# The row of softmax maxima by a 32x32 block turn and four small DMAs, in place of matmuls and a ScalarE copy

## The chip, the cores and the metric

One Trainium2 chip, all 8 NeuronCores, one program. Each core takes half of the query rows of one of four sequences: core c has sequence c // 2, and of its 1024 rows those with parity c % 2, so 512 rows. Cores exchange nothing. The metric is device time in microseconds (us) of the slowest core; the median of three runs is quoted beside the profiled execution's own time.

## The reference

A transformer layer in fp32: layer norm, attention with 16 heads of 64, residual, then layer norm, a gated feed-forward of width 384, layer norm and residual again. The attention is what matters here:

```
q, k, v = x @ wq, x @ wk, x @ wv              # 16 heads of 64, 1024 rows
scores  = q @ k.T / 8, masked causally
weights = softmax(scores)                     # row maximum subtracted
heads   = weights @ v
```

## The kernel before

Names: PE is TensorE, DVE is VectorE, ACT is ScalarE, POOL is GpSimd, SP is SyncE. fp32 operands are split into a high and a low fp16 part, and products are added up from two or three fp16 products.

**What one head does.** A core has 4 blocks of 128 query rows and 8 tiles of 128 keys, cut causally into 5 slots of up to 512 columns (SLOTS, L53). For each head:

- *s* items (max_scores, L599): scores with queries on the partitions, 5 banks of 512 columns, computed only for their row maxima. DVE reduces each bank (row_max, L960, the reduce at L968), combines partial maxima (L976) and writes neg_max, 128 queries by 4 blocks, as minus the maximum over 64 in fp16 (L980).
- *m* item (L563 to L569): four matmuls with one column of neg_max as the weights and the 128x128 identity as the moving side turn the maxima into a row of 512 in a PSUM bank, on partition 64. ACT copies that row (L808, 1x512) into partition 64 of qs, the stacked query operand.
- *st* items (scores, L626): the scores again, now with keys on the partitions, one item for each slot. The key operand holds 64 in row 64, so the row of maxima is subtracted inside the matmul of L645/L646. The first st item of a head waits for the row (L634) and for the low part of the queries (L636).
- ACT takes the exponential of each slot (L822) into p_f and rounds it to p_hi (L831); POOL, or in some slots DVE, subtracts to get p_lo (L1161, L993).
- *pv* items (values, L650): weights times values (L680, L681, L684); DVE normalises (L1001, L1005).
- Every two heads (a pair u): *k*, *q* and *v* items project the next pairs, ACT and DVE split the result into high and low parts, and SP copies the parts into place.

**Order.** One list, ITEMS (schedule(), L180), written out by hand, sets the order of work on PE, ACT and POOL, and DVE follows nearly the same list. Each engine runs its share in that order and waits on semaphores. In a slot (h, j) the list has: the st item, one or two s items that run 8 slots ahead (S_LEAD), a projection, the m item of head h + 1 in slot (h, 3) (M_LEAD), a pv item of head h - 1. So the maxima of head h are complete on DVE in slot (h-1, 1), are turned on PE in slot (h-1, 3), and are first used in slot (h, 0).

**SP's queue.** For each pair u from 1 to 7 SP issues ten SBUF-to-SBUF DMAs in this order (L477 to L513): two keys_high (L486) when k_hi of pair u is made in slot (2u-3, 1); queries_high of the even head (L494, L496); keys_low of the even head (L490); queries_high and keys_low of the odd head; the two low parts of the queries (L513). SP works in order: a wait or an issue holds up all that stands behind it. The s items of head 2u begin in slot (2u-2, 2) and need keys_high, keys_low and queries_high of that head.

The heart of the m item and of the wait for it:

```
for c, i in enumerate(MAX_ORDER):                                   # L567, PE
    last = mm(bank[HEAD:HEAD + 1, i * P:(i + 1) * P], neg_max[:, u % 2, c:c + 1], ident16[:, :], ...)
nc.scalar.copy(qs[(u // 2) % K_BUFS][u % 2][HEAD:HEAD + 1, 3, :],   # L808, ACT
               misc_bank(n)[HEAD:HEAD + 1, :]).then_inc(misc_hi, 1)
pe.wait_ge(misc_hi, misc_at("m", h, 0) + 1)                         # L634, PE, before st of slot (h, 0)
```

Of the kernel before, what the change touches and what calls it, by code (L numbers as in the profile page):

```python
# [28 lines left out]
P = 128  # L29
# [54 lines left out]
NM = len(MAX_BANKS)  # L84
FIRST_DIAGONAL = 2
assert NM == NS
MAX_ORDER = [3, 2, 0, 1]

# [31 lines left out]
K_BUFS = 3  # L122
# [57 lines left out]
def schedule():  # L180

    at = beside()
    items, c = list(START), 2 * NM
    for n in range(NS, (HEADS - 1) * NS):
        h, j = divmod(n, NS)
        items.append(("st", h, j))
        for _ in range(2):
            if c < min(n + 1 + S_LEAD, HEADS * NM):
                items.append(("s", *divmod(c, NM)))
                c += 1  # L190
        if (h, j) in at:
            items.append(("misc", *at[h, j]))
        if (n + M_LEAD) % NS == 0:
            items.append(("misc", "m", (n + M_LEAD) // NS, 0))
        if h >= 1 and j >= 1:
            items.append(("pv", h - 1, j - 1))
        if (h, j - 2) in at and at[h, j - 2][0] == "o":
            items.append(("y", at[h, j - 2][1], 0))
    return items + END
# [20 lines left out]
def build(nc, xk, xo, wq, wk, wv, wo, wg, wu, wd, ident_in, aux_q, aux_k, key_cols, key_ones, out):  # L220
# [8 lines left out]
    def sem(name):  # L229
        return ctx.enter_context(nc.semaphore(name))  # L230

    with ctx:
# [35 lines left out]
        p_hi = sb("p_hi", [P, 2, CHUNKS_P, GROUP], F16)  # L268
        p_lo = sb("p_lo", [P, 2, CHUNKS_P, GROUP], F16)
        part_max = sb("part_max", [P, 2, 6], F32)  # L270
        neg_max = sb("neg_max", [P, 2, BLOCKS], F16)
        recip = sb("recip", [P, 2, BLOCKS], F32)
        o_n = sb("o_n", [P, 2, BLOCKS, P], F32)
        oT_hi = sb("oT_hi", [P, 2, ROWS], F16)
# [46 lines left out]
        def o_blocks(h, i0, i1):  # L321
# [13 lines left out]
        k_stacked = [[sem(f"k_stacked{b}{h}") for h in range(2)] for b in range(K_BUFS)]  # L335
        q_lo_stacked = [[sem(f"q_lo_stacked{b}{h}") for h in range(2)] for b in range(K_BUFS)]
        q_stacked = [[sem(f"q_stacked{b}{h}") for h in range(2)] for b in range(K_BUFS)]
        out_done = sem("out_done")

        const_made, ident16_made, ones_made = (  # L340
# [9 lines left out]
        xn_done = sem("xn_done")  # L350

        misc_filled, misc_hi, misc_lo = sem("misc_filled"), sem("misc_hi"), sem("misc_lo")
        s_ready, max_done, neg_max_made = (
            sem(n) for n in ("s_ready", "max_done", "neg_max_made"))
        st_ready, exp_done = sem("st_ready"), sem("exp_done")
        hi_done = {e: sem(f"hi_by_{e}") for e in ("act", "dve")}
        lo_done = {e: sem(f"lo_by_{e}") for e in ("dve", "pool")}
# [12 lines left out]
        def lo_count(n):  # L370

            return LOW_ORDER.index(MISC[n]) + 1

        def stackings(u):

# [71 lines left out]
        @block.sync  # L447
        def _(sp):

            xv = xk.rearrange("(t p) d -> p t d", p=P)  # L450
            for g in range(2):
                sp.dma_start(x_sb[:, g * 4:(g + 1) * 4, :], xv[:, g * 4:(g + 1) * 4, :]).then_inc(x_in[g], 16)
            sp.dma_start(ident[:, :], ident_in).then_inc(const_in, 16)

            def spare(b):

                two = slice(2 * b, 2 * b + 2)
                sp.dma_start(qs_all[HEAD:P, two, 1:4, :].rearrange("p n q c -> p n (q c)"),
                             aux_q.rearrange("p q c -> p (q c)").unsqueeze(1).to_broadcast([HEAD, 2, 3 * ROWS])
                             ).then_inc(spare_in[b], 16)  # L460
                sp.dma_start(ks_all[HEAD:P, two, 1, :], aux_k.unsqueeze(1).to_broadcast([HEAD, 2, SEQ])
                             ).then_inc(spare_in[b], 16)

            spare(0)
            for w in FIRST_WEIGHTS:
                sp.dma_start(w_raw[:, w, 1:, :].rearrange("p u c -> p (u c)"), (wq, wk, wv)[w][:, P:]).then_inc(w_in[w], 16)
            sp.dma_start(key_cols_sb[:, :], key_cols).then_inc(key_in, 16)
            sp.dma_start(key_ones_sb[:, :], key_ones).then_inc(key_in, 16)
            spare(1)
            sp.dma_start(w_raw[:, 3, :, :].rearrange("p u c -> p (u c)"), wo).then_inc(w_in[3], 16)  # L470
            spare(2)
            for f, src in enumerate((wg, wu, wd)):
                sp.dma_start(f_int[:, f, :], src).then_inc(f_in, 16)
            sp.dma_start(xo_sb[:, :, :], xo.rearrange("(i p) d -> p i d", p=P)).then_inc(xo_in, 16)


            for u in range(1, PAIRS):  # L477
                b = u % K_BUFS
                if u >= K_BUFS:
                    sp.wait_ge(st_ready, (2 * (u - K_BUFS) + 2) * NS)  # L480

                def rows(h):
                    return slice(h * HEAD, (h + 1) * HEAD)

                def keys_high(h):
                    sp.dma_start(ks[b][h][0:HEAD, :, :], k_hi[rows(h), u % 2, :].unsqueeze(1).to_broadcast([HEAD, 2, SEQ])  # L486
                                 ).then_inc(k_stacked[b][h], 16)

                def keys_low(h):
                    sp.dma_start(ks[b][h][HEAD:P, 0, :], k_lo[rows(h), u % 2, :]).then_inc(k_stacked[b][h], 16)  # L490

                def queries_high(h):
                    q = q_hi[rows(h), u % 2, :]
                    sp.dma_start(qs[b][h][0:HEAD, 0:3, :], q.unsqueeze(1).to_broadcast([HEAD, 3, ROWS])  # L494
                                 ).then_inc(q_stacked[b][h], 16)
                    sp.dma_start(qs[b][h][HEAD:P, 0, :], q).then_inc(q_stacked[b][h], 16)  # L496

                sp.wait_ge(misc_hi, misc_at("k", u, 1) + 1)
                keys_high(0)
                keys_high(1)  # L500
                sp.wait_ge(misc_hi, misc_at("q", u, 0) + 1)
                queries_high(0)
                if u == 1:
                    sp.wait_ge(misc_lo, lo_count(misc_at("k", u, 0)))
                    sp.wait_ge(staged_lo, len(STAGED))
                else:
                    sp.wait_ge(misc_lo, lo_count(misc_at("k", u, 1)))
                keys_low(0)
                queries_high(1)
                keys_low(1)  # L510
                sp.wait_ge(misc_lo, lo_count(misc_at("q", u, 0)))
                for h in range(2):
                    sp.dma_start(qs[b][h][0:HEAD, 3, :], q_lo[rows(h), u % 2, :]).then_inc(q_lo_stacked[b][h], 16)  # L513

            for m in range(2):
                sp.wait_ge(out_ready, m + 1)
                sp.dma_start(out.rearrange("(i p) d -> p i d", p=P)[:, 2 * m:2 * m + 2, :],
                             out_sb[:, 2 * m:2 * m + 2, :]).then_inc(out_done, 16)
            sp.wait_ge(out_done, 32)

        @block.tensor
        def _(pe):
# [23 lines left out]
            def misc(kind, u, half):  # L546
# [16 lines left out]
                elif kind == "m":  # L563
                    pe.wait_ge(neg_max_made, u + 1)
                    if u == 0:
                        pe.wait_ge(ident16_made, 1)
                    for c, i in enumerate(MAX_ORDER):  # L567
                        last = mm(bank[HEAD:HEAD + 1, i * P:(i + 1) * P], neg_max[:, u % 2, c:c + 1], ident16[:, :],  # L568
                                  start=True, stop=True)  # L569
                else:  # L570
                    w = "qkv".index(kind[0])
# [54 lines left out]
            def scores(h, j):  # L626
# [4 lines left out]
                else:  # L631
                    wait_misc_out(same_bank(len(FIRST_BANKS), 2 + n))
                if j == 0:
                    pe.wait_ge(misc_hi, misc_at("m", h, 0) + 1)  # L634
                    if h >= 2:
                        pe.wait_ge(q_lo_stacked[(h // 2) % K_BUFS][h % 2], stackings(h // 2) * 16)  # L636
                k, q = ks[(h // 2) % K_BUFS][h % 2], qs[(h // 2) % K_BUFS][h % 2]
# [262 lines left out]
        def _(dve):  # L900
# [14 lines left out]
                ts(veps[:, ln, 0:n], mv[:, ln, 0:n, 1], eps, None, ALU.add).then_inc(veps_done[ln], 1)  # L915

            nc.vector.memset(zeros[:, :], 0.0).then_inc(zeros_made, 1)
            for p in (p_hi, p_lo):
                nc.vector.memset(p[:, :, PADS[0]::PADS[1] - PADS[0], :], 0.0).then_inc(pads_made, 1)

# [39 lines left out]
            def row_max(h, c):  # L960

                n = h * NM + c
                parts, cols = MAX_BANKS[c]
                dve.wait_ge(s_ready, n + 1)
                if c == 0 and h >= 2:
                    dve.wait_ge(neg_max_made, h - 1)
                keys = parts[0][2] * P
                nc.vector.tensor_reduce(part_max[:, h % 2, cols],  # L968
                                        s_ps[:, n % 2, 0:len(parts) * keys].rearrange("p (i k) -> p i k", k=keys),
                                        AX_X, ALU.max, negate=True).then_inc(max_done, 1)  # L970
                if c == NM - 2 and h >= 2:
                    dve.wait_ge(misc_filled, misc_at("m", h - 2, 0) + 1)
                if c >= NM - 2:
                    k = c - (NM - 2)
                    dve.wait_ge(max_done, n)
                    ts(neg_max[:, h % 2, k:k + 1], part_max[:, h % 2, 2 + k:3 + k], part_max[:, h % 2, k:k + 1],  # L976
                       1.0 / MAX_UNIT, ALU.min, ALU.mult)
                if c == NM - 1:
                    dve.wait_ge(max_done, n + 1)
                    ts(neg_max[:, h % 2, 2:4], part_max[:, h % 2, 4:6], 1.0 / MAX_UNIT, None, ALU.mult  # L980
                       ).then_inc(neg_max_made, 1)

            def split(h, j):
                if hi_by(h, j) == "dve":
# [287 lines left out]
```

## Time and profile before

| | us |
|---|---|
| median of 3 runs (lowest to highest) | 176.13 (175.46 to 176.64) |
| profiled execution, its own time | 175.62 |
| span of its slowest core, core 4, first to last instruction | 173.8 |
| spans of the eight cores | 169.0 to 173.8 |
| granted TensorE clock of core 4, mean | 0.963 |

The span is that of one core in one execution; the 1.8 us between the span and the execution's own time lie around the program. Heads run from about 28 us to about 150 us; before that come loads and the first norms, after it the feed-forward part. A line number is that of the kernel before; a time in a timeline is counted from the span's start.

### The profile page before, as it was taken

The numbers are of one execution on the slowest core, as the hardware profiler recorded it, in microseconds if no ns is written. First come the engines' busy times: TensorE is split into PE (matmuls) and PEld (weight loads), VectorE is DVE, ScalarE is ACT, GpSimd is POOL, SyncE is SP. The second block draws the span as 40 slices with busy tenths as digits, with TensorE's granted clock in tenths as the row PEclk, the third lists the DMA queues.
The fourth block names the chain that finished last, engine by engine and source line by source line (L and its number), as shares of the span: only waits on it lengthen the run. The fifth ranks groups of instructions, "written<-read, shape, count | busy, mean of one in ns | idle before, by whom it ended". The sixth has DMA issues, their size and how long they took to land.

```text
span 173.8 us, 5340 instructions; the slowest of 8 cores (169.0 to 173.8 us)
## 1 busy us (share of the span) xinstructions
PE 148.4 (85%) x1994; PEld 106.2 (61%) x1994; DVE 136.0 (78%) x321; ACT 127.8 (74%) x263; POOL 111.2 (64%) x162
## 2 busy tenths in 40 slices
PE   7578287789999989997999999999999995798740
PEld 2222153545876878685778868877888884653530
DVE  1876248989899988888698979789897789456683
ACT  4136076978899997998799899989989994443702
POOL 1540664969786986798379969957778937033331
PEclk9978969999999999999999999999999999999975
DMA  4999996763730860192049008604900000000002
GB/s 139 205 280 172 201 178 135 175 145 66 191 85 0 190 138 12 37 234 67 4 96 219 22 6 203 133 6 113 207 18 4 2 4 0 6 0 0 4 0 60
DMA packets 13178, 16.31 MB, mean 94 GB/s; under 512 B 1632, under 2 KB 9184, under 8 KB 13152
## 3 DMA queue, kind: packets, MB, share of 16 engines
q1 hardware_dynamic: 12720, 15.77, 40.6%
q8 instruction: 16, 0.26, 0.7%
q10 hardware_dynamic: 432, 0.20, 0.4%
q14 instruction: 10, 0.08, 0.2%
HBM read 5.60 MB, written 0.26 MB: 34 GB/s over the span
## 4 chain that ended last, share of the span: by engine, by line
PE 42%; POOL 15%; DVE 14%; DMA 10%; issue 8%; ACT 5%; SPq 3%; POOLq 0%; ACTq 0%; DVEq 0%
POOL p_lo L1161 13%; DMA w_raw<-wv 8%; PE st_ps L643 5%; PE st_ps L645 4%; DVE part_max L968 4%; PE o_ps L680 4%; PE s_ps L620 3%; PE o_ps L684 3%; PE o_ps L681 3%; PE misc_ps L533 3%; PE misc_ps L535 3%; PE misc_ps L534 3%; DMA ks_all<-k_lo 2%; PE s_ps L622 2%; PE misc_ps L568 1%
## 5 line engine op out<-in xcount | busy, mean ns | idle before, releaser
L1161 POOL TENSOR_TENSOR p_lo<-p_f,p_hi 128x448 f16<-128x448 f32 (+1 forms) x69 | 73.9, 1082 | 22.8 <-ACT p_hi L831 18.5
L968 DVE TENSOR_REDUCE part_max<-s_ps 128x1 f32<-128x512 f32 (+1 forms) x80 | 53.9, 683 | 10.4 <-PE s_ps L622 9.0
L822 ACT ACTIVATE p_f<-st_ps 128x448 f32<-128x448 f32 (+1 forms) x80 | 44.8, 562 | 7.4 <-PE st_ps L646 6.9
L831 ACT CAST p_hi<-p_f 128x448 f16<-128x448 f32 (+1 forms) x76 | 44.2, 581 | 0.0
L680 PE MATMUL o_ps<-v_ext,p_hi 128*128 128x65 f16 x300 | 33.0, 193 | 0.0
L643 PE MATMUL st_ps<-qs_all,ks_all 128*128 128x512 f16 (+7 forms) x128 | 32.8, 285 | 0.1
L681 PE MATMUL o_ps<-v_ext,p_hi 128*128 128x64 f16 x300 | 32.9, 193 | 0.0
L684 PE MATMUL o_ps<-v_ext,p_lo 128*128 128x65 f16 x300 | 29.8, 194 | 0.0
L680 PEld LDWEIGHTS o_ps<-v_ext,p_hi 128*128 128x128 f16 x300 | 27.2, 98 | 3.3
L645 PE MATMUL st_ps<-qs_all,ks_all 65*128 65x448 f16 (+6 forms) x112 | 29.1, 273 | 0.0
L681 PEld LDWEIGHTS o_ps<-v_ext,p_hi 128*128 128x128 f16 x300 | 26.1, 97 | 1.8
L684 PEld LDWEIGHTS o_ps<-v_ext,p_lo 128*128 128x128 f16 x300 | 24.0, 97 | 0.0
L646 PE MATMUL st_ps<-qs_all,ks_all 128*128 128x64 f16 x128 | 23.4, 193 | 0.0
L620 PE MATMUL s_ps<-ks_all,qs_all 128*128 128x512 f16 (+1 forms) x64 | 20.6, 327 | 2.4 <-DVE part_max L968 1.1
L646 PEld LDWEIGHTS st_ps<-qs_all,ks_all 128*128 128x128 f16 x128 | 12.6, 98 | 5.2
L622 PE MATMUL s_ps<-ks_all,qs_all 128*128 128x128 f16 x128 | 15.0, 220 | 0.5 <-DVE part_max L968 0.5
L1122 POOL TENSOR_TENSOR rstd<-veps,minus_half 128x2 f32<-128x2 f32 (+1 forms) x8 | 6.3, 793 | 13.3 <-DVE veps L915 13.3
L643 PEld LDWEIGHTS st_ps<-qs_all,ks_all 128*128 128x128 f16 x128 | 11.9, 97 | 2.4 <-ACT qs_all L808 0.5
L950 DVE SCALAR_TENSOR_TENSOR v_ext<-misc_ps,v_ext 128x512 f16<-128x512 f32 x13 | 9.0, 689 | 4.0 <-ACT v_ext L813 4.0
L622 PEld LDWEIGHTS s_ps<-ks_all,qs_all 128*128 128x128 f16 x128 | 10.2, 98 | 3.0 <-DVE part_max L968 0.9
L1150 POOL TENSOR_SCALAR w_raw<-w_raw 128x128 f32<-128x128 f32 x21 | 6.5, 310 | 8.0 <-DMA w_raw<-wv 8.0
L645 PEld LDWEIGHTS st_ps<-qs_all,ks_all 65*128 65x128 f16 x112 | 10.8, 97 | 0.9
(223 smaller groups left out, 347.7 us busy)
## 6 DMA issues: line engine op xcount, KB each, us to landing
ks_all<-k_hi SPq DMA_DIRECT2D x14, 256.0 KB, 3.6
qs_all<-q_hi SPq DMA_DIRECT2D x14, 192.0 KB, 3.7
ks_all<-k_lo SPq DMA_DIRECT2D x14, 128.0 KB, 3.1
qs_all<-aux_q SPq DMA_DIRECT2D x3, 384.0 KB, 10.3
qs_all<-q_hi SPq DMA_DIRECT2D x14, 64.0 KB, 3.6
qs_all<-q_lo SPq DMA_DIRECT2D x14, 64.0 KB, 2.2
ks_all<-aux_k SPq DMA_DIRECT2D x3, 256.0 KB, 13.7
x_sb<-xk SPq DMA_DIRECT2D x2, 256.0 KB, 4.1
```

Source lines behind the costliest of these rows:

```text
L620: last = mm(o[:, 0:full * P], q[:, 0, rows], k[:, 0, t0 * P:(t0 + full) * P], start=True, stop=True)
L622: last = mm(o[:, (t - t0) * P:(t - t0 + 1) * P], q[:, 1 + t % 2, rows], k[:, 1, t * P:(t + 1) * P], start=True, stop=True)
L643: mm(o, k[:, 0, key], q[:, 0, q0:ROWS], start=True, stop=False)
L645: mm(o[:, GROUP:], k[0:HEAD + 1, 1, key], q[0:HEAD + 1, 3, q1:ROWS], start=False, stop=False)
L646: last = mm(o[:, 0:GROUP], k[:, 1, key], q[:, 3, q0:q1], start=False, stop=True)
L680: mm(o, chunk(p_hi, t), value(t)[:, HEAD:2 * HEAD + 1], start=start, stop=False)
L681: mm(o[:, 0:HEAD], chunk(p_hi, t), value(t)[:, 0:HEAD], start=False, stop=False)
L684: return mm(o, chunk(p_lo, t), value(t)[:, HEAD:2 * HEAD + 1], start=False, stop=stop)
L822: nc.scalar.activation(p_f[:, j, 0:SLOT_WIDTH[j]], st_ps[:, (h * NS + j) % 2, 0:SLOT_WIDTH[j]], ACT.Exp).then_inc(exp_done, 1)
L831: nc.scalar.copy(slot_part(p_hi, h, j), p_f[:, j, 0:SLOT_WIDTH[j]]).then_inc(hi_done["act"], 1)
L968: nc.vector.tensor_reduce(part_max[:, h % 2, cols], s_ps[:, n % 2, 0:len(parts) * keys].rearrange("p (i k) -> p i k", k=keys), AX_X, ALU.m ...
L1161: gp.tensor_tensor(slot_part(p_lo, h, j), p_f[:, j, 0:SLOT_WIDTH[j]], slot_part(p_hi, h, j), ALU.subtract).then_inc(lo_done["pool"], 1)
```

## The change

From head 2 on (ROW_BY_PE = 2) there is no m item. DVE writes neg_max in block order into a 32-column buffer whose other columns are zero, the last two columns by two instructions of the form of L976 in place of the one of L980, waits for its own result, and turns the buffer in 32x32 blocks into max_rows: row i of each group of 32 partitions then holds 32 maxima of block i. SP issues four DMAs for each head, one for each block, each from 4 partitions x 32 values to 128 values on partition 64 of qs. Those of the even head of pair u - 1 stand between keys_high and queries_high of pair u, those of the odd head behind the low parts of the queries of pair u, those of heads 14 and 15 behind everything. The first st item of a head waits for its four DMAs. The m items leave the list, so the projections share the two PSUM banks among fewer items.

```diff
-MAX_ORDER = [3, 2, 0, 1]
+ROW_BY_PE = 2
...
-        if (n + M_LEAD) % NS == 0:
+        if (n + M_LEAD) % NS == 0 and (n + M_LEAD) // NS < ROW_BY_PE:
             items.append(("misc", "m", (n + M_LEAD) // NS, 0))
...
+            def max_row(h):
+
+                if not ROW_BY_PE <= h < HEADS:
+                    return
+                if h >= 2 * K_BUFS:
+                    sp.wait_ge(st_ready, (h - 2 * K_BUFS + 1) * NS)
+                sp.wait_ge(spare_in[(h // 2) % K_BUFS], 32)
+                sp.wait_ge(max_turned, h + 1 - ROW_BY_PE)
+                for i in range(BLOCKS):
+                    to = qs[(h // 2) % K_BUFS][h % 2][HEAD:HEAD + 1, 3, i * P:(i + 1) * P]
+                    sp.dma_start(to.rearrange("p (g r) -> p g r", r=32), max_rows[i:P:32, h % 2, :]
+                                 ).then_inc(max_row_in[(h // 2) % K_BUFS][h % 2], 16)
...
                 keys_high(0)
                 keys_high(1)
+                if u > 1:
+                    max_row(2 * u - 2)
                 sp.wait_ge(misc_hi, misc_at("q", u, 0) + 1)
                 queries_high(0)
...
                     sp.dma_start(qs[b][h][0:HEAD, 3, :], q_lo[rows(h), u % 2, :]).then_inc(q_lo_stacked[b][h], 16)
+                if u > 1:
+                    max_row(2 * u - 1)
+            max_row(HEADS - 2)
+            max_row(HEADS - 1)
...
                 if j == 0:
-                    pe.wait_ge(misc_hi, misc_at("m", h, 0) + 1)
+                    if h < ROW_BY_PE:
+                        pe.wait_ge(misc_hi, misc_at("m", h, 0) + 1)
+                    else:
+                        pe.wait_ge(max_row_in[(h // 2) % K_BUFS][h % 2], max_rows_by(h) * 16 * BLOCKS)
...
                 if c == NM - 1:
                     dve.wait_ge(max_done, n + 1)
-                    ts(neg_max[:, h % 2, 2:4], part_max[:, h % 2, 4:6], 1.0 / MAX_UNIT, None, ALU.mult
-                       ).then_inc(neg_max_made, 1)
+                    for i in range(2):
+                        last = ts(neg_max[:, h % 2, i:i + 1], part_max[:, h % 2, 4 + i:5 + i],
+                                  part_max[:, h % 2, 4 + i:5 + i], 1.0 / MAX_UNIT, ALU.min, ALU.mult)
+                    last.then_inc(neg_max_made, 1)
+                    if h >= ROW_BY_PE:
+                        dve.wait_ge(neg_max_made, h + 1)
+                        if h >= 2 + ROW_BY_PE:
+                            dve.wait_ge(max_row_in[(h - 2) // 2 % K_BUFS][h % 2], max_rows_by(h - 2) * 16 * BLOCKS)
+                        nc.vector.transpose(max_rows[:, h % 2, :], neg_max[:, h % 2, :]).then_inc(max_turned, 1)
```

The rest of the diff clears the 32-column buffer once at the start on DVE, declares the buffer and the semaphores, and changes the column order of neg_max.

## Rows read from the trace of the kernel before

**Rows 1.** The profile's page: the span, and the chain that ended last by engine.

```profile
span 173.8 us, 5340 instructions; the slowest of 8 cores (169.0 to 173.8 us)
...
PE 42%; POOL 15%; DVE 14%; DMA 10%; issue 8%; ACT 5%; SPq 3%; POOLq 0%; ACTq 0%; DVEq 0%
```

**Rows 2.** Busy time in one stretch: PE, PEld, DVE, ACT, POOL, granted clock, DMA.

```profile
63.50:119.00 55.50, 54.35 (x845) 42.50 (x846) 47.47 (x99) 50.69 (x106) 44.21 (x63) 1.00 0.37 85
```

**Rows 3.** The chain that ended last: start us, us, what; around one m item.

```profile
96.48 0.21 PE s_ps L620
96.69 0.31 PE misc_ps L568 x4
97.00 0.14 PE o_ps L680
```

**Rows 4.** Groups by line and form: busy us, mean ns, idle before.

```profile
L980 DVE TENSOR_SCALAR neg_max<-part_max 128x2 f16<-128x2 f32 x16 | 9.3, 581 | 0.0
...
L808 ACT CAST qs_all<-misc_ps 1x512 f16<-1x512 f32 x14 | 8.1, 577 | 0.3
...
L976 DVE TENSOR_SCALAR neg_max<-part_max 128x1 f16<-128x1 f32 x32 | 6.6, 206 | 0.0
```

**Rows 5.** SP's timeline in pairs 3 and 7: start us, us issuing, what.

```profile
56.09 1.28 SPq L486 DMA_DIRECT2D ks_all<-k_hi  x2
...
63.12 1.25 SPq L513 DMA_DIRECT2D qs_all<-q_lo  x2
...
118.26 1.27 SPq L486 DMA_DIRECT2D ks_all<-k_hi  x2
119.60 0.68 SPq L494 DMA_DIRECT2D qs_all<-q_hi  x1
...
121.36 0.69 SPq L490 DMA_DIRECT2D ks_all<-k_lo  x1
...
124.06 1.28 SPq L513 DMA_DIRECT2D qs_all<-q_lo  x2
```

**Rows 6.** DMAs of lines 513 and 517: issuing ns min/median/max, and landing from issue.

```profile
L513 SPq DMA_DIRECT2D qs_all<-q_lo x14: 594/602/1521, 36.0 to 124.7; - x14
...
DMA to landing us min/median/max: 2.0/2.2/3.7
...
L517 SPq DMA_DIRECT2D out<-out_sb x2: 392/396/400, 170.6 to 171.6; - x2
```

**Rows 7.** PE's timeline: first st item of heads 4, 5, 12 to 15; s of head 14.

```profile
59.68 0.38 PE L643 MATMUL st_ps<-qs_all,ks_all 128*128 128x512 f16 x1
...
68.14 0.38 PE L643 MATMUL st_ps<-qs_all,ks_all 128*128 128x512 f16 x1
...
121.84 0.38 PE L643 MATMUL st_ps<-qs_all,ks_all 128*128 128x512 f16 x1
...
125.00 0.38 PE L620 MATMUL s_ps<-ks_all,qs_all 128*128 128x512 f16 x1
...
129.77 0.38 PE L643 MATMUL st_ps<-qs_all,ks_all 128*128 128x512 f16 x1
...
135.12 0.38 PE L643 MATMUL st_ps<-qs_all,ks_all 128*128 128x512 f16 x1
...
140.94 0.38 PE L643 MATMUL st_ps<-qs_all,ks_all 128*128 128x512 f16 x1
```

**Rows 8.** DVE's timeline: the last step of neg_max for heads 12, 14 and 15.

```profile
118.11 0.84 DVE L980 TENSOR_SCALAR neg_max<-part_max 128x2 f16<-128x2 f32 x1
...
132.08 0.52 DVE L980 TENSOR_SCALAR neg_max<-part_max 128x2 f16<-128x2 f32 x1
...
137.43 0.55 DVE L980 TENSOR_SCALAR neg_max<-part_max 128x2 f16<-128x2 f32 x1
```

**Rows 9.** Who waited for whom, PE from 60 to 142 us: us in total, times, longest.

```profile
PEld s_ps L620 <- DVE part_max L968: 1.8, 2, 1.2
...
PE s_ps L620 <- DVE part_max L968: 1.1, 1, 1.1
PE s_ps L620 <- DMA ks_all<-k_lo: 0.5, 1, 0.5
```

More of the change, by code:

```diff
@@ L270, in build @@
         part_max = sb("part_max", [P, 2, 6], F32)
-        neg_max = sb("neg_max", [P, 2, BLOCKS], F16)
+        neg_max = sb("neg_max", [P, 2, 32], F16)
+        max_rows = sb("max_rows", [P, 2, 32], F16)
         recip = sb("recip", [P, 2, BLOCKS], F32)
@@ L337, in build @@
         q_stacked = [[sem(f"q_stacked{b}{h}") for h in range(2)] for b in range(K_BUFS)]
+        max_row_in = [[sem(f"max_row_in{b}{h}") for h in range(2)] for b in range(K_BUFS)]
         out_done = sem("out_done")
@@ L352, in build @@
         misc_filled, misc_hi, misc_lo = sem("misc_filled"), sem("misc_hi"), sem("misc_lo")
-        s_ready, max_done, neg_max_made = (
-            sem(n) for n in ("s_ready", "max_done", "neg_max_made"))
+        s_ready, max_done, neg_max_made, max_turned, spread_cleared = (
+            sem(n) for n in ("s_ready", "max_done", "neg_max_made", "max_turned", "spread_cleared"))
         st_ready, exp_done = sem("st_ready"), sem("exp_done")
@@ L372, in lo_count, with max_rows_by @@
             return LOW_ORDER.index(MISC[n]) + 1
+        def max_rows_by(h):
+            return stackings(h // 2)
         def stackings(u):
@@ L566, in misc @@
                         pe.wait_ge(ident16_made, 1)
-                    for c, i in enumerate(MAX_ORDER):
-                        last = mm(bank[HEAD:HEAD + 1, i * P:(i + 1) * P], neg_max[:, u % 2, c:c + 1], ident16[:, :],
+                    for i in range(BLOCKS):
+                        last = mm(bank[HEAD:HEAD + 1, i * P:(i + 1) * P], neg_max[:, u % 2, i:i + 1], ident16[:, :],
                                   start=True, stop=True)
@@ L917, in _ @@
             nc.vector.memset(zeros[:, :], 0.0).then_inc(zeros_made, 1)
+            nc.vector.memset(neg_max[:, :, :], 0.0).then_inc(spread_cleared, 1)
             for p in (p_hi, p_lo):
@@ L970, in row_max @@
                                         AX_X, ALU.max, negate=True).then_inc(max_done, 1)
-                if c == NM - 2 and h >= 2:
-                    dve.wait_ge(misc_filled, misc_at("m", h - 2, 0) + 1)
+                if c == NM - 2:
+                    if h < 2:
+                        dve.wait_ge(spread_cleared, 1)
+                    elif h < 2 + ROW_BY_PE:
+                        dve.wait_ge(misc_filled, misc_at("m", h - 2, 0) + 1)
+                    else:
+                        dve.wait_ge(max_turned, h - 1 - ROW_BY_PE)
                 if c >= NM - 2:
@@ L975, in row_max @@
                     dve.wait_ge(max_done, n)
-                    ts(neg_max[:, h % 2, k:k + 1], part_max[:, h % 2, 2 + k:3 + k], part_max[:, h % 2, k:k + 1],
+                    ts(neg_max[:, h % 2, 3 - k:4 - k], part_max[:, h % 2, 2 + k:3 + k], part_max[:, h % 2, k:k + 1],
                        1.0 / MAX_UNIT, ALU.min, ALU.mult)
```

## The prediction

> **What bounds the kernel now.** I read the page first: the chain that ended last lies 42% on PE, the largest share by far [rows 1]. The share is an average, so next I asked for busy time in the stretch of heads 4 to 11: of 55.5 us PE is busy 54.35, ACT 50.69, DVE 47.47, POOL 44.21, at a granted clock of 1.00 [rows 2]. The reader should see that PE sets the pace there, that ACT has about a tenth to spare and that no engine has much. The chain in order of time then shows that the m item stands on the path: its four matmuls take 0.31 us of PE between the s item before and the pv item behind [rows 3]. So up to here the change looks good. What decides is whether the row arrives as early as it does now, and that is read from three timelines laid side by side: SP's [rows 5], PE's [rows 7] and DVE's [rows 8].
>
> **What is removed.** Fourteen m items at 0.31 us of PE are 4.3 us, nearly all on the path while PE sets the pace [rows 3]. Fourteen ACT copies at 0.58 us are 8.1 us of ACT [rows 4]; ACT has slack until head 11, so there they are worth little, and only in the last heads would they count. On DVE the step of L980 goes, 0.58 us on average [rows 4].
>
> **What is added on DVE.** Two instructions of the form of L976, 0.21 us each by themselves [rows 4], a wait for the own result, and the block turn, which no row shows. By the nearest rows the turn costs between 0.21 us (a small instruction) and 0.58 us (the mean of L980) [rows 4]; I take 0.2, as it is a 32-column instruction. Together some 0.5 to 0.6 us against the 0.58 removed: nothing, within 0.4 us a head either way, and DVE has 8 us of slack in the stretch of [rows 2], which covers it. The maxima of head 12 are then turned at about 118.7 us, where L980 now starts at 118.11 [rows 8].
>
> **What is added on SP.** Four DMAs a head. No row shows a DMA of 256 bytes. What the rows show is that issuing costs SP 0.60 us for 64 KB (L513) and about the same, 1.27 us for two, for 256 KB (L486): size hardly matters, count does [rows 5, 6]. The shortest issue in reach is the 0.40 us of L517 [rows 6]. Below that I have no row; the bound from below is no cost, from above the 1.5 us of the longest issue of L513, where SP is held up [rows 6]. I take 0.62 us from issue to issue, from L513, the nearest in kind (SBUF to SBUF): 2.5 us for four. From the issue to landing L513 takes 2.0 us at the least and 2.2 in the median, with 64 KB to move [rows 6]; I take 2.0, with 1.7 and 2.4 as ends.
>
> **The even heads.** Count from the start of keys_high, t0. The first row DMA can start behind both keys_high, 1.35 us after t0 (118.26 to 119.60) [rows 5]; the maxima are turned by then (118.7), so SP doesn't wait for DVE. The fourth starts 3 x 0.62 = 1.86 us later and lands 2.0 us after that: t0 + 5.2. PE wants the row at its first st item: 121.84 - 118.26 = 3.6 us after t0 in pair 7, and 59.68 - 56.09 = 3.6 us in pair 3 [rows 5, 7]. So PE stands still 1.6 us longer than now, and the 0.31 us that the m item gave up is waited away as well. Pairs 2 to 7 do this, six times. PE works in order, so all its later work, and with it ACT's exponential, stands behind this wait.
>
> **What is queued behind the rows.** queries_high, keys_low and the odd head's parts start 2.5 us later. keys_low of pair 7 would be issued at 123.9 instead of 121.36 [rows 5]. The s item of head 14 that needs it runs at 125.00 [rows 7], 1.6 us later through the stall above: 126.6; the DMA lands about 126.1 if it takes the 2.2 us of L513's median [rows 6]. That just holds. It is already near the edge: PE waits for this very DMA once, 0.5 us [rows 9].
>
> **The odd heads.** Their row DMAs start when the low parts of the queries are out: 125.34 + 2.5 in pair 7 (7.1 us after t0 before), 64.37 + 2.5 in pair 3 (8.3 us) [rows 5]. The fourth lands 1.86 + 2.0 us later: 131.7 and 70.7. PE wants them at 129.77 and 68.14 [rows 7]: 1.9 and 2.6 us late, the even head's delay included, not on top of it. If SP's held-up issues become short through the pauses, ten DMAs take 6.4 us, the rows land at t0 + 12.75, and the delay is 0.7 to 1.25 us; then the even head's 1.6 less 0.31 = 1.3 us is what remains. So a pair loses between 1.3 and 2.25 us; I take 1.8, the middle, as both pairs lie between. Six pairs: 10.8 us (7.8 to 13.5).
>
> **The last two heads.** Nothing is in front on SP, yet the way is longer than the lead. In head 14 L980 starts at 132.08 [rows 8]; turned at 132.65, the fourth row DMA lands 3.9 us later, 136.5, and PE wants it at 135.12 [rows 7]: 1.4 us. In head 15: 137.43, 137.95, 141.85, against 140.94: 0.9 us. Together 2.3 us.
>
> **The sum.** 10.8 + 2.3 = 13.1 us. From that I take 1.1: PE now waits some 2.3 us in the stretch for DVE's maxima and for the DMA (the waits of PE and PEld for L968 overlap, so they count once) [rows 9], and while PE stands still DVE and ACT catch up, so about half of these waits goes. The removed work of PE is counted already, since the delays are measured against the times at which PE wants the row now. So +12 us on the profiled execution's own 175.62 us (1.8 us more than its span of 173.8 [rows 1]), 187.6. The median of the runs is 0.5 us above that execution: 188.0 us.
>
> **The rivals.**
> *A, faster: issuing is nearly free.* It decides at t0 + 3.3, where PE would want the row without the m item. With 1.35 and a landing of 1.7 us, three issues must fit in 0.25 us, 0.08 each. Then no row is late and the 4.3 us of PE come out: 172 us. For it: a descriptor list of four entries is far shorter than any in the trace. Against it: 64 KB and 256 KB cost the same to issue [rows 5, 6]. The Trainium skill, in "DMA: Bandwidth & Descriptors", section "Issuing engines are not separate DMA queues", says that the time a sequencer takes to initiate a DMA is usually small relative to the DMA itself; by that rule this rival holds. The trace disagrees, with 0.60 us of issue against 2.0 us to landing for L513 [rows 6].
> *B, mostly hidden: a small DMA issues in 0.40 us, as L517, and lands in 1.8.* The even row lands at t0 + 1.35 + 1.2 + 1.8 = 4.35, 0.75 us late, 0.45 after the m item's 0.31; the odd head's rows at t0 + 6.4 + 1.6 + 1.2 + 1.8 = 11.0 are in time. Six times 0.45 plus 0.5 for head 14: 3.2 us, 179.3 us. For it: L517 is the shortest issue seen. Against it: it writes to another memory.
> *C, worse: SP is held up.* If the row DMAs take 0.8 us each to issue, the ten others 7.7 us as in pairs 3 and 7 on average, and a landing 2.4 us, the odd rows come at t0 + 7.7 + 3.2 + 2.4 + 2.4 = 15.7, where PE wants them at 11.5 to 12.05: about 4 us a pair, 24 us, plus 2.0 and 1.5 for the last heads: 204 us. For it: some issues of L513 take 1.5 us [rows 6]. Against it: the medians don't.
>
> **How the numbers follow.** Forecast (issue near 0.6) 0.69, by itself 182 to 196 us, from a pair's 1.3 with a landing at its low end to 2.25 with its high end. A 0.07, B 0.14, C 0.10. A measurement of this kernel tells about 1% from no change, 1.8 us. Faster: A less what falls within 1%, 0.06. Same: the low part of B and the rest of A, 0.07. Slower: 0.87. The range that leaves out no more than 2 in 10 takes in most of B at the lower end and the mild part of C at the upper: 179.5 to 197.
>
> **What would show it.** In the changed kernel's profile: PE should wait for the DMA into qs at L643 (first st item) in nearly every head from 2 on, 1 to 2 us each, and this wait should be the largest of PE's; SP should show 56 issues of about 0.6 us, back to back; rows should land about 2 us after issue; the period of a pair should be 17 to 17.8 us instead of 15.5 (four pairs in 118.26 - 56.09) [rows 5]; the slack that this gives should lower the shares of ACT and POOL. Wrong would be: issues of 0.2 us or less; a PE wait mostly for DVE's turn (then the block turn or its wait was priced too low); a granted clock under 1.00 between 40 and 140 us (then the stalls cost more than their length); or a stall only in heads 14 and 15, in which case SP's order does no harm and the loss is 2 us.

## The result and the profile after

| | us |
|---|---|
| median of 4 runs, before | 175.89 |
| median of 4 runs, changed | 188.19 (187.78 to 189.67) |
| ratio, 95% interval | 1.071 (1.064 to 1.078) |
| profiled execution, span of its slowest core (core 2) | 187.97, 186.1 |

Some executions run a few per cent longer while one die shows a lower clock; the ratios here and below leave these out, so e3 stands below with its ratio times 175.9 (the median of all its ten runs is 179.1) and e7, profiled in such an execution, without a period.

The change costs 12.3 us where 12 had been forecast. The page of the changed kernel, its span, its busiest engine, its chain by engine and PE's group at the first matmul of an st item (L671, L643 before):

```profile
span 186.1 us, 5301 instructions; the slowest of 8 cores (181.0 to 186.1 us)
...
PE 148.5 (80%) x1938; PEld 107.0 (58%) x1938; DVE 134.3 (72%) x352; ACT 119.5 (64%) x249; POOL 111.6 (60%) x162
...
PE 51%; DVE 13%; issue 12%; DMA 9%; ACT 6%; SPq 5%; POOL 3%; ACTq 0%; POOLq 0%; DVEq 0%
...
L671 PE MATMUL st_ps<-qs_all,ks_all 128*128 128x512 f16 (+7 forms) x128 | 33.4, 289 | 15.2 <-issue 15.0
```

The last row is the one to stop at: 15 us of idle time on PE in front of one line, with the releaser "issue", a word for time in which the profile shows nothing that was waited for. The view of who waited for whom says how it falls (us in total, times, longest):

```profile
ACT p_f L850 <- PE st_ps L674: 27.7, 24, 2.9
PEld st_ps L671 <- issue: 16.5, 12, 2.5
PE st_ps L671 <- issue: 15.0, 10, 2.4
```

Ten waits of up to 2.4 us, in ten of the fourteen heads whose row comes by DMA, and ACT behind PE. In this trace no landing is recorded for the row DMAs, so their waits can't carry their name; L671 stands behind the wait for the row, and two timelines speak for this one (e1 and e12 below confirm it). First SP's in pairs 3 and 7 (start us, us issuing), then PE's at the waits (idle time before in brackets):

```profile
55.43 1.36 SPq L505 DMA_DIRECT2D ks_all<-k_hi  x2
56.90 2.66 SPq L493 DMA_DIRECT2D qs_all<-max_rows  x4
59.60 0.65 SPq L513 DMA_DIRECT2D qs_all<-q_hi  x1
...
126.44 1.36 SPq L505 DMA_DIRECT2D ks_all<-k_hi  x2
127.92 2.63 SPq L493 DMA_DIRECT2D qs_all<-max_rows  x4
```

```profile
60.63 0.38 PE L671 MATMUL st_ps<-qs_all,ks_all 128*128 128x512 f16 x1 [1.88 <-issue]
...
64.38 0.38 PE L645 MATMUL s_ps<-ks_all,qs_all 128*128 128x512 f16 x1 [0.44 <-DMA ks_all<-k_lo]
...
68.66 0.38 PE L671 MATMUL st_ps<-qs_all,ks_all 128*128 128x512 f16 x1
...
131.74 0.38 PE L671 MATMUL st_ps<-qs_all,ks_all 128*128 128x512 f16 x1 [1.98 <-issue]
139.31 0.38 PE L671 MATMUL st_ps<-qs_all,ks_all 128*128 128x512 f16 x1
...
145.47 0.38 PE L671 MATMUL st_ps<-qs_all,ks_all 128*128 128x512 f16 x1 [1.08 <-issue]
```

Set beside [rows 5, 7]: the first st item of an even head came 3.6 us after keys_high began (59.68 - 56.09) and now comes 5.2 us after (60.63 - 55.43), 5.3 in pair 7; in both it stands still 1.9 to 2.0 us, and it goes on 1.1 to 1.2 us after the fourth row DMA left SP. The odd heads 5 (68.66) and 13 (139.31) show no wait. The four pairs from 3 to 7 took 15.54 us each before and take 17.75 now on the slowest core (15.33 to 15.54 on the eight cores before, 16.85 to 17.80 now). The turn on DVE costs what was assumed; after it the maxima of head 12 are ready 0.43 us after keys_high began, so SP, not DVE, is late:

```profile
126.66 0.21 DVE L1022 STREAM_TRANSPOSE max_rows<-neg_max 128x32 f16<-128x32 f16 x1
```

One thing stands in no row of before. Busy time by stretch (PE, PEld, DVE, ACT, POOL, granted clock, DMA), in pairs 5 and 6, and in steps of 2 us around the stall of pair 6:

```profile
91.00:109.00 18.00, 15.60 (x220) 11.91 (x216) 12.77 (x32) 12.85 (x27) 12.50 (x18) 0.91 0.36 81
109.00:127.00 18.00, 16.16 (x237) 12.53 (x235) 13.58 (x34) 13.50 (x29) 12.74 (x19) 0.91 0.35 82
...
112.00:114.00 2.00, 0.24 (x2) 0.15 (x3) 0.85 (x3) 0.00 (x0) 1.92 (x4) 1.00 0.08 23
114.00:116.00 2.00, 2.00 (x14) 1.46 (x13) 0.81 (x2) 1.05 (x2) 1.07 (x2) 0.53 0.86 196
116.00:118.00 2.00, 2.00 (x14) 1.38 (x13) 1.16 (x2) 1.64 (x3) 1.65 (x4) 0.62 0.88 201
118.00:120.00 2.00, 2.00 (x37) 1.76 (x35) 1.90 (x7) 1.82 (x6) 1.16 (x1) 1.00 0.26 62
```

Before, the granted clock was 1.00 in heads 4 to 11 [rows 2]. Now, right behind a stall in which PE was busy 0.24 of 2 us, it is 0.53 and 0.62 for 4 us, near the lower of its two levels (1.2 of 2.4 GHz), before it is back at 1.00. Pair 7, whose stall is as long, stays at 1.00. On the eight cores together, 17 of the 48 stretches of 18 us from 37 to 145 us are under 1.00; in the kernel before, none is.

### The profile page after: what moved, and what is told of

Read it like the earlier page. It is cut to its first block, busy times and chain, and to the rows that moved or that the text cites. A ratio compares the mean times of both kernels' runs of the same rounds, so it can differ in the third digit from the quotient of the medians.

```text
span 186.1 us, 5301 instructions; the slowest of 8 cores (181.0 to 186.1 us)
## 1 busy us (share of the span) xinstructions
PE 148.5 (80%) x1938; PEld 107.0 (58%) x1938; DVE 134.3 (72%) x352; ACT 119.5 (64%) x249; POOL 111.6 (60%) x162
## 4 chain that ended last, share of the span: by engine, by line
PE 51%; DVE 13%; issue 12%; DMA 9%; ACT 6%; SPq 5%; POOL 3%; ACTq 0%; POOLq 0%; DVEq 0%
PE st_ps L671 7%; DMA w_raw<-wv 7%; PE st_ps L673 5%; PE s_ps L645 4%; PE o_ps L712 4%; PE o_ps L708 4%; PE o_ps L709 4%; DVE part_max L997 3%; PE s_ps L647 3%; PE misc_ps L558 3%; PE misc_ps L559 3%; PE misc_ps L560 3%; DMA ks_all<-k_lo 2%; PE misc_ps L552 2%; PE st_ps L674 2%
## 5 line engine op out<-in xcount | busy, mean ns | idle before, releaser
L671 PE MATMUL st_ps<-qs_all,ks_all 128*128 128x512 f16 (+7 forms) x128 | 33.4, 289 | 15.2 <-issue 15.0
L673 PE MATMUL st_ps<-qs_all,ks_all 65*128 65x448 f16 (+6 forms) x112 | 29.6, 278 | 0.0
L708 PEld LDWEIGHTS o_ps<-v_ext,p_hi 128*128 128x128 f16 x300 | 28.0, 98 | 1.7
L709 PEld LDWEIGHTS o_ps<-v_ext,p_hi 128*128 128x128 f16 x300 | 26.2, 97 | 3.4
L671 PEld LDWEIGHTS st_ps<-qs_all,ks_all 128*128 128x128 f16 x128 | 12.0, 98 | 18.8 <-issue 16.5
L674 PEld LDWEIGHTS st_ps<-qs_all,ks_all 128*128 128x128 f16 x128 | 12.7, 99 | 5.6 <-issue 0.5
## 6 DMA issues: line engine op xcount, KB each, us to landing
ks_all<-k_lo SPq DMA_DIRECT2D x14, 128.0 KB, 2.4
```

The lines of the kernel that those rows point to most:

```text
L671: mm(o, k[:, 0, key], q[:, 0, q0:ROWS], start=True, stop=False)
L673: mm(o[:, GROUP:], k[0:HEAD + 1, 1, key], q[0:HEAD + 1, 3, q1:ROWS], start=False, stop=False)
L674: last = mm(o[:, 0:GROUP], k[:, 1, key], q[:, 3, q0:q1], start=False, stop=True)
L708: mm(o, chunk(p_hi, t), value(t)[:, HEAD:2 * HEAD + 1], start=start, stop=False)
L709: mm(o[:, 0:HEAD], chunk(p_hi, t), value(t)[:, 0:HEAD], start=False, stop=False)
```

## The experiments

Twelve kernels in three groups. The ratio is to the kernel before on the same chip; "period" is the mean length of pairs 3 to 6, from keys_high to keys_high, on the slowest core (e3: core 2).

| | median us | ratio, 95% | period us |
|---|---|---|---|
| before | 175.9 | 1 | 15.54 |
| changed | 188.2 | 1.071 (1.064 to 1.078) | 17.75 |
| e1_no_copy | 172.4 | 0.981 (0.974 to 0.989) | 14.86 |
| e2_aside | 178.8 | 1.019 (1.008 to 1.030) | 16.46 |
| e3_one_dma | 177.6 (1.0094 x 175.9) | 1.009 (1.004 to 1.015) | 15.80 |
| e4_odd_by_dma | 176.0 | 1.001 (0.996 to 1.006) | 15.38 |
| e5_row_first | 195.8 | 1.120 (1.109 to 1.132) | 18.91 |
| e6_act_queue | 191.2 | 1.085 (1.070 to 1.099) | 17.73 |
| e7_keep_warm | 185.4 | 1.051 (1.039 to 1.063) | |
| e8_four_more | 212.3 | 1.214 (1.202 to 1.227) | 20.84 |
| e9_four_more_warm | 200.6 | 1.142 (1.133 to 1.151) | 18.97 |
| e10_row_first_warm | 192.1 | 1.097 (1.088 to 1.105) | 18.17 |
| e11_changed_again | 187.9 | 1.071 (1.064 to 1.077) | 17.79 |
| e12_keep_warm_again | 185.4 | 1.056 (1.048 to 1.063) | 16.98 |

**Which part costs: e1 to e4.** e1 keeps the turn on DVE and drops the copy and the waits for it, PE's and DVE's own:

```diff
-                for i in range(BLOCKS):
-                    sp.dma_start(to..., max_rows[i:P:32, h % 2, :]).then_inc(max_row_in[...], 16)
...
-                        pe.wait_ge(max_row_in[...], max_rows_by(h) * 16 * BLOCKS)
```

> The changed kernel without its 56 row DMAs and without PE's wait for them; DVE's turn stays. From head 2 on the row of maxima is not subtracted. Theory W (PE waits for the row): all that the copy costs goes, the removed matmuls and ScalarE copies remain as a gain, 171 to 174 us. Rival Q (the other ten copies of a pair are pushed back on SP): the same 171 to 174 us, as the row DMAs are gone. Rival D (VectorE's two more instructions and its turn cost the time): 186 to 188 us, as all of VectorE's work stays.

Measured 172.4: taking out the m items and the copies and adding the turn gains 3.3 us by the ratio. Copying and waiting then cost 15.8 us (188.2 - 172.4), and DVE is cleared. PE, sooner at its s items now, waits there for the keys' low parts in four heads, 4.1 us together, though no row DMA stands in the queue:

```profile
PE s_ps L642 <- DMA ks_all<-k_lo: 4.1, 4, 1.6
```

e2 issues all 56 DMAs in their place, into a buffer that nobody reads, and PE doesn't wait:

```diff
-                    to = qs[(h // 2) % K_BUFS][h % 2][HEAD:HEAD + 1, 3, i * P:(i + 1) * P]
+                    to = aside[HEAD:HEAD + 1, h % 2, i * P:(i + 1) * P]
...
-                        pe.wait_ge(max_row_in[...], max_rows_by(h) * 16 * BLOCKS)
```

> All 56 row DMAs are issued in their places, but into a buffer that nobody reads, and PE does not wait for them. From head 2 on the row of maxima is not subtracted. Theory W: PE's wait is gone and SP's queue as long as before; the time falls to 172 to 178 us (up to 1 us a pair may stay where keys_low of the even head comes late). Rival Q: the push on SP's queue is untouched, 184 to 188 us, and PE then waits at the s items of even heads for the DMA of keys_low.

Measured 178.8, between the two. Pushing SP's queue costs 6.4 us by itself, and the view of waits says where: the s items of every even head from 4 to 14 wait for keys_low, 1.0 to 1.9 us each, 9.3 us where e1 had 4.1.

```profile
PE s_ps L648 <- DMA ks_all<-k_lo: 9.3, 6, 1.9
```

In the changed kernel this wait shows once in pair 3, with 0.44 us: while PE waits for the row, keys_low comes in. So two late transfers lie on top of each other there, and mending one uncovers the other.

e3 issues and awaits the DMA of block 0 alone:

```diff
-                for i in range(BLOCKS):
+                for i in range(1):
...
-                        pe.wait_ge(max_row_in[...], max_rows_by(h) * 16 * BLOCKS)
+                        pe.wait_ge(max_row_in[...], max_rows_by(h) * 16)
```

> One row DMA for each head, that of block 0, waited for; three blocks are left out, so three quarters of the row of maxima are not subtracted from head 2 on. W with the issue time as the cause (three issues of 0.55 us less ahead of the landing): the row lands 1.65 us sooner, 3.6 us after the start of keys_high, 0.3 us later than PE could use it: 172 to 176 us. W with the landing itself as the cause (about 2 us whatever the count): most of the loss stays, 182 us or more.

Measured 177.6, again between. Three issues less give back 10.6 us; the one that is left costs 5.2 us over e1. That doesn't make three issues worth 10.6 us of lateness. On core 2, in pair 3, SP's rows and PE's read:

```profile
53.46 1.31 SPq L505 DMA_DIRECT2D ks_all<-k_hi  x2
54.86 0.67 SPq L493 DMA_DIRECT2D qs_all<-max_rows  x1
```

```profile
58.16 0.38 PE L671 MATMUL st_ps<-qs_all,ks_all 128*128 128x512 f16 x1 [1.38 <-issue]
```

The row comes 4.7 us after keys_high began (4.5 to 4.8 in pairs 3 to 6), only 0.5 us sooner than with four DMAs and not the 1.65 us expected, and 3.3 us after its own issue. In the even heads 2 to 12 PE still waits 8.7 us, of 12.0 in the changed kernel. The waits of the odd and of the last heads, 3.0 us there, are gone; the other 4 us or so of the 10.6 were not taken apart, and the clock (below) can be up to 2.5 of them. So a single DMA behind keys_high is late already, and the issues come on top.

e4 sends only the rows of odd heads 3 to 13 by DMA and keeps the m item for the others:

```diff
-ROW_BY_PE = 2
+BY_DMA = [h for h in range(3, HEADS - 1) if h % 2]
```

> Only the odd heads 3 to 13 get their row by DMA; the even heads and head 15 by PE and ScalarE as before the change. W: the loss lies in the even heads, whose rows stand behind keys_high; without them SP reaches the odd head's rows 2.3 us sooner and they are in time: 173.5 to 176 us, the best case six matmul groups of 0.31 us less. If the odd heads' rows are late on their own: 178 to 182 us.

Measured no difference from before. The loss lies in the even heads; on balance the odd heads by DMA cost nothing (two of the six wait, 0.45 and 1.19 us), and gain nothing that can be measured either.

**Another order, another queue, and a dose: e5, e6, e8.** e5 moves the even row ahead of the keys:

```diff
+                if u > 1:
+                    max_row(2 * u - 2)
                 keys_high(0)
                 keys_high(1)
-                if u > 1:
-                    max_row(2 * u - 2)
```

> The even heads' four row DMAs are issued ahead of the two keys_high instead of behind them; nothing else changes. In the changed kernel's trace the turn of an even head ends 0.43 us after t0 (126.87 against 126.44), so the row goes out 0.9 us earlier and PE's wait for it in an even head falls from 1.9 to about 1.0 us. Theory 'the row alone decides': six times 0.9, 5.5 us less, 182 to 184 us (ratio 1.035 to 1.045). Theory 'both decide' (the row, and behind it keys_low, which the earlier run with unread copies showed to be 1 to 2 us late by itself): keys_low goes out no earlier, so the time saved at the st item is waited again at the s items of the same heads, on keys_low; 186 to 189 us (1.055 to 1.075), with PE waiting 1 us or more at the first s item in even heads.

Measured 195.8, worse than either. The step "the row comes sooner" did hold, and PE waits for it 0.37 us in pair 3. But behind it keys_low lands at 65.0, 4.4 us after its issue, and PE stands still for 3.27 us (SP's rows, then PE's):

```profile
55.29 2.10 SPq L493 DMA_DIRECT2D qs_all<-max_rows  x4
57.43 1.33 SPq L505 DMA_DIRECT2D ks_all<-k_hi  x2
...
60.56 0.64 SPq L509 DMA_DIRECT2D ks_all<-k_lo  x1
```

```profile
58.47 0.38 PE L671 MATMUL st_ps<-qs_all,ks_all 128*128 128x512 f16 x1 [0.37 <-issue]
...
65.05 0.38 PE L645 MATMUL s_ps<-ks_all,qs_all 128*128 128x512 f16 x1 [3.27 <-DMA ks_all<-k_lo]
```

The page's table of DMAs has keys_low landing in 3.1 us in the median here, in 2.4 in the changed kernel. There the rows space the large transfers out, here these run together again; that this is the reason fits, but no run tests it by itself. It is 0.7 us a pair of the miss; e10 takes up the rest.

e6 issues the even rows from ACT's queue, two behind slot (h-1, 2) and two behind (h-1, 3):

```diff
+                    if item[0] == "st" and item[2] in (2, 3):
+                        max_row(item[1] + 1, (2, 3).index(item[2]))   # even heads: act.dma_start, two blocks
```

> The rows of even heads are issued on ScalarE's own DMA queue, two behind slot (h-1, 2) and two behind slot (h-1, 3); the rows of odd heads stay on SP. Theory (SP's queue in the first half of a pair is the loss): no row and no key is pushed, so the time comes near that of the kernel without copies (172.4): 172.5 to 176 us, ratio 0.98 to 1.00; PE's wait at the first st item under 0.5 us in even heads. Rival 'the way itself is too long' (issue plus landing, wherever it is issued): 180 us or more with waits of 1 us at the st item. Rival 'ACT has no room' (1.8 us of issuing in every second head, where the copies took 0.58 in every head): 177 to 181, with PE waiting for the exponential.

Measured 191.2: my theory fell. The rival "the way itself is too long" named the time and the wait, and the one on ACT's room has a part too, as ACT's timeline and then PE's in pair 3 show:

```profile
57.54 1.49 ACTq L871 DMA_DIRECT2D qs_all<-max_rows  x2
59.23 0.60 ACT L841 ACTIVATE q_hi<-misc_ps 128x512 f16<-128x512 f32 x1 [1.39 <-issue]
59.48 0.65 ACTq L871 DMA_DIRECT2D qs_all<-max_rows  x1
...
60.16 0.50 ACTq L871 DMA_DIRECT2D qs_all<-max_rows  x1
```

```profile
62.76 0.38 PE L671 MATMUL st_ps<-qs_all,ks_all 128*128 128x512 f16 x1 [2.40 <-issue]
```

The turn ended at 57.45 and PE wanted the row at 60.36, 2.9 us later. Four issues and a landing don't fit in that: the last issue began at 60.16, 3.1 us after keys_high (57.03), and so 0.5 us sooner than from SP's queue (3.6), but PE went on 2.6 us after it, where it was 1.6 to 1.7 with SP. Why the way from ACT's queue is a us longer behind the issue stays open. Two issues also kept ACT from its next copy, the one that makes q_hi, for 1.39 us, and SP's queries wait for that copy. So not SP's queue as such but the length of the way, on top of where it begins, makes the even row late.

e8 puts four more DMAs of the same size, into an unread buffer, ahead of each even row:

```diff
+                if h % 2 == 0:
+                    for i in range(BLOCKS):
+                        sp.dma_start(aside[HEAD:HEAD + 1, 0, i * P:(i + 1) * P]..., max_rows[i:P:32, 0, :])
```

> Ahead of the four row DMAs of every even head SP issues four more of the same size into a buffer that nobody reads. Theory (time of issue on SP, one for one): 2.2 to 2.5 us more in each of the six even heads 2 to 12, and about that in head 14: 202 to 205 us (ratio 1.15 to 1.17), PE's wait at the st item of an even head about 4 us. Rival (the loss is a landing of about 2 us that all of them share, and issues overlap it): under 194 us.

Measured 212.3, some 8 us above the theory. The granted clock of its slowest core is 0.81 in two stretches of 18 us.

**The clock: e7 and e9 to e12.** e7 gives PE something to do in front of its wait, without bringing the row any sooner:

```diff
+                if j == 0 and h >= 2 and h % 2 == 0:
+                    for _ in range(4):
+                        mm(st_ps[:, n % 2, :], zeros[:, 0:P], zeros[:, :], start=True, stop=True)
                 if j == 0:
```

> As the changed kernel, but PE runs four matmuls of 512 columns on zeros (0.85 us at the full clock) into the st bank ahead of its wait for an even head's row, so the stand-still of 1.9 us becomes about 1.0; the row comes no earlier. Theory 'the stalls also cost clock': the stretches with a granted clock of 0.91 in pairs 5 and 6 go to 1.00, and 1.2 to 1.4 us come back in each of two pairs: 185 to 187 us (ratio 1.05 to 1.065). Theory 'the stall costs its length only': 188 to 189.5 us, ratio 1.07 to 1.08.

Measured 185.4, as the theory of the clock had it, but not side by side with the changed kernel on one chip. So both ran again:

> The changed kernel itself, for a comparison on one chip with the next: 187 to 189.5 us, ratio 1.065 to 1.078.

> The same kernel as the earlier one with four matmuls on zeros ahead of the wait for an even row, now beside the changed kernel on one chip. Theory (clock): 184 to 186 us, ratio 1.045 to 1.06, at least 1.8 us under the changed kernel. Rival (no cost of clock; the earlier 185.4 was chance): within 1 us of the changed kernel.

187.9 and 185.4: 2.5 us. In e12 PE's row in pair 6, and the clock in pairs 5 and 6 (the stretch is the same as above), read:

```profile
111.45 1.03 PE L660 MATMUL st_ps<-zeros 128*128 128x512 f16 x4
113.42 0.39 PE L674 MATMUL st_ps<-qs_all,ks_all 128*128 128x512 f16 x1 [0.93 <-DMA qs_all<-max_rows]
```

```profile
91.00:109.00 18.00, 16.95 (x257) 12.79 (x254) 14.62 (x38) 14.39 (x32) 13.77 (x20) 1.00 0.34 81
109.00:127.00 18.00, 16.95 (x266) 13.06 (x263) 14.86 (x36) 14.59 (x31) 13.51 (x19) 1.00 0.40 94
```

The wait now bears the name of the DMA, the row still comes 5.1 us after keys_high (113.42 - 108.29), and the period falls from 17.79 to 16.98 us. Over all eight cores, 17 of the 48 stretches are under 1.00 in e11, and one in e12. The same was done to the two misses. e9 is e8 with sixteen such matmuls in the same place:

> The kernel with four more DMAs ahead of every even row (212.3 us, where issue alone gave 202 to 205), and in it sixteen matmuls of 512 columns on zeros (3.4 us at the full clock) ahead of PE's wait of about 4.0 us for an even head's row. Theory (the rest, 7 to 10 us, is the lower granted clock behind the long stalls): 202 to 206 us, ratio 1.15 to 1.175, granted clock at 1.00 in nearly all stretches between 40 and 150 us. Rival (the eight DMAs cost more than their issue, in landing or in what stands behind them): 209 us or more, ratio 1.19 or more.

Measured 200.6, 11.7 us under e8 (12.7 by the ratios, as the two ran on different chips). On its slowest core one stretch of 18 us reads

```profile
73.00:91.00 18.00, 16.92 (x222) 11.98 (x220) 12.11 (x30) 11.81 (x26) 12.55 (x21) 1.00 0.34 78
```

where the slowest core of e8 had

```profile
73.00:91.00 18.00, 13.96 (x178) 10.30 (x176) 10.98 (x28) 10.16 (x22) 11.99 (x19) 0.81 0.30 71
```

With the clock held, four more issues cost 15.2 us over e12 (200.6 - 185.4) in seven even heads, 2.2 us each: what four take on SP (2.1 to 2.7 us), one for one. It lies just under the range that I gave.

e10 is e5 with eight matmuls on zeros into the s bank, ahead of the wait for the keys:

```diff
+                        if h % 2 == 0:
+                            for _ in range(8):
+                                mm(s_ps[:, n % 2, :], zeros[:, 0:P], zeros[:, :], start=True, stop=True)
                         pe.wait_ge(k_stacked[b][h % 2], stackings(h // 2) * 32)
```

> The kernel with the even rows ahead of keys_high (195.75 us, where 'both decide' gave 186 to 189), and in it eight matmuls on zeros (1.7 us) ahead of PE's wait of about 2.5 us for the keys at the first s item of an even head. Theory (its miss is the granted clock of 0.72 behind the wait for keys_low): 187 to 190 us, ratio 1.065 to 1.085. Rival (the keys come too late, by their full 2.6 us, and the clock does no more than shift it): 193 us or more, ratio 1.10 or more.

Measured 192.1, between theory and rival and nearer the rival: 3.6 us of e5's excess were clock (4.2 by the ratios, again on different chips). With the clock held in both, the order of e5 is 6.7 us worse than that of the change (192.1 - 185.4), in six pairs 1.1 us each. The keys are later by about that: in pair 3 keys_low lands 9.7 us after SP's first issue of the pair (65.0 - 55.29) in e5 and 8.95 us (64.38 - 55.43) in the changed kernel. How much of it is the issue and how much the slower landing was not separated.

No kernel here beats the one before by a row by DMA. e1 shows that 3.3 us could be had if the row cost nothing, and e4 that sending it by DMA only where it comes in time gives none of that.

## Why the prediction came out, step by step

- **PE sets the pace, and the row's lead decides: shown.** e1 and e4 place the loss in the copy and the wait, and in the even heads. The wait was announced for nearly every head from 2 on; it came in every even one and in three of seven odd ones.
- **What is removed and what DVE gets: right.** The turn takes 0.21 us, 0.2 assumed, and no wait for it shows at the row.
- **Issue and landing: the sum right, its terms not.** The shortest and the median issue are 0.49 us, where 0.62 was taken, but the first of the four begins 1.47 us after t0 and the fourth 2.15 us behind it in pairs 3 and 7, where 1.35 and 1.86 were taken; from the start of the fourth issue to PE's first st item it is 1.6 to 1.7 us, where 2.0 was taken. The errors cancel. The Trainium skill, in "DMA: Bandwidth & Descriptors", section "Issuing engines are not separate DMA queues", calls the sequencer's time to initiate a DMA usually small relative to the DMA; this trace doesn't agree, with 0.49 us against 1.6 to 1.7 us for one, and 2.1 to 2.8 us for four. Rival A needed issues of 0.08 us and fell with them. By e3 free issues wouldn't have saved it: a single row DMA behind keys_high is there at t0 + 4.5 to 4.8, where A needed t0 + 3.3. That the two keys_high ahead of it hold it fits (they land in 3.8 us in the median, and in e5, with the rows ahead of them, PE goes on 1.6 us after the fourth issue), but no run tests it by itself.
- **The even heads: right.** The row arrives at t0 + 5.2 and 5.3, as worked out, and e8 with e9 confirms that each further issue ahead of the row adds its full time. Below four that doesn't hold (e3: 0.5 us for three).
- **"That just holds", of keys_low: right only behind the late row.** In the changed kernel the wait is 0.44 us in pair 3; without the late row it is 1.0 to 1.9 us in every pair (e2). The step took the 2.2 us of L513, which moves 64 KB; keys_low moves 128 KB, and the trace of the kernel before already had it at 3.1 us (`ks_all<-k_lo SPq DMA_DIRECT2D x14, 128.0 KB, 3.1`), with which it would have landed at 127.0, behind its s item at 126.6. It did not enter the sum, but anyone who mends the row meets it next (e5).
- **The odd heads: the size missed.** 1.8 us a pair was the middle of two cases, and the text had both pairs between them, though its own 2.6 us for pair 3 lies above the upper 2.25. What came is the milder case: the odd head starts 12.9 us after t0 in pair 7 (139.31 - 126.44; 12.75 worked out) and 13.2 in pair 3, which is 1.4 and 1.2 us later than before, so the even head's delay, 1.3, is what remains. The pauses let SP issue its other DMAs at 0.6 us each, and the odd head's four rows are through in 3.3 us, where 3.86 was worked out. Only two odd heads before the last pair show a wait, 0.45 and 1.00 us, and whether the longer one is for the row stays open: it ends 1.7 us after the last row DMA left SP, not 1.1. So a pair loses about 1.4 us by waits alone (16.98 - 15.54, from e12) and not 1.8.
- **The last two heads: 2.3 forecast, 1.15 measured.** From the start of DVE's last step of neg_max to the first st item it is 3.85 us in both, where 4.4 was worked out (136.5 - 132.08) with the longer issue and landing; before, it was 3.04 and 3.51 us [rows 7, 8], so the delay is 0.8 and 0.35.
- **Missing from the sum: the clock.** The text had named a granted clock under 1.00 as something that would make it wrong, and priced nothing for it. It costs 2.5 us here (e11 against e12). By the runs the sum is 6 x 1.44 + 1.15 + 2.5 = 12.3 us; the 1.1 us taken off for waits that go is in the 1.44 already. So the pairs were 2.2 us too high and the last two heads 1.15, while the 1.1 taken off and the missing clock made it 3.6 too low. That the total came within half a us of 12.3 is luck: errors of about the same size with opposite signs.
- **Rivals.** A (172) is the time of e1, where nothing is copied. B (0.40 us of issue, 1.8 of landing, 179.3) had the issues too short. C (SP held up) falls with the rows of SP.

## What to carry to other kernels

When a short computation on the busy engine is replaced by small DMAs, lay the time at which the last one lands beside the time at which the consumer wants it; here 0.31 us of PE and a copy of 0.58 us were traded for a way of about four issues and a landing. Count what is queued ahead of the new DMAs (here keys_high: even one DMA behind it came too late) and behind them too, and test the latter by issuing them without anybody waiting: a second late transfer can hide behind the first. And where the consumer is TensorE, price the granted clock behind a stall as well as the stall; a kernel with a few idle matmuls in front of the wait tells the two apart.

## What the runs showed of the hardware that I had not expected

- The granted clock fell to 0.53 right behind some stalls of 2 us and not behind others of the same length. In e8, with stalls of about 4 us, it was worth 11.7 us of 212, in the changed kernel 2.5.
- The same 128 KB land in 2.4 us in the median in the changed kernel, where row DMAs stand between the large ones, and in 3.1 in e5, where they stand ahead of them (3.2 in e1 without any row DMAs).
- A single DMA of 256 bytes behind two of 256 KB had PE waiting until 3.3 us after its issue (e3, pair 3); with four, PE went on 1.6 to 1.7 us after the fourth was issued.
- Two DMAs issued from ACT's queue held up ACT's next instruction for 1.39 us.
